# A graph-attention layer with the node tiles stationary on TensorE and the output accumulated turned

### What does this kernel compute?

```python
h = jnp.maximum(_layernorm(x, axis=-1), 0.0)          # "node"
hw = h @ W
s1, s2 = hw @ a[:256, 0], hw @ a[256:, 0]
e = jax.nn.leaky_relu(s1[:, None] + s2[None, :], negative_slope=0.01)
e = jnp.where(adj > 0, e, -9e15)
att = jax.nn.softmax(e, axis=1)
out = x + hw + att @ h
```

### What was edited?

In the matmuls the roles are exchanged: a 128x128 tile of node_hi or node_lo is stationary, 512 columns of p_hi or p_lo move, 12 matmuls a step, and the output stands turned (features on the partitions) in 4 banks. The ones columns go. ScalarE writes its weights to PSUM (`w_psum`, two banks, one buffer), where VectorE reads them; VectorE adds each masked tile to a running sum in the last two banks (`add_to_sum`); GpSimd makes p_lo, now in four buffers. At the end of a block ScalarE copies the sum tile and the four banks out, TensorE adds the sum tile over its partitions (`sum_weights`) and turns the output back in 16 transposes (`turn_out`), ScalarE scales the turned tiles (`scale_out`), and two DMAs add them to the output. For that time the first three steps of the next block run on banks 0 and 1 alone and are then made up on banks 2 and 3. The row loads move to the queue of SyncE, the adjacency loads also wait for the sum, and the weights' scale goes from 2^-1 to 2^-21. The diff, cut:

```diff
-    LS = 2
+    LS = 4
+    LATE = 3
...
+        W0, S0 = NACC, NACC + IH
+        w_psum = psum[:, W0:W0 + IH, :].rearrange("p s i -> p (s i)")
+        sum_psum = psum[:, S0:S0 + IH, :].rearrange("p s i -> p (s i)")
...
+            def refill_at(b, q, u):
+                n = b * T + q * U + 2 * u
+                sp.wait_ge(p_lo_ready, n + 2 - U)
+                sp.wait_ge(sum_done, n + 2 - U)
+                load_adj(u, b * NP + q * (U // 2) + u)
...
+            def low(step, k, free=True):
+                pool.wait_ge(p_hi_ready, step + 1)
+                if free:
+                    pool.wait_ge(step_done, step - (LS - 1))
+                nc.gpsimd.tensor_tensor(p_lo[:, k % LS, :], ring_f[:, k, :], p_hi[:, k % HS, :].bitcast(F32),
+                                        ALU.subtract).then_inc(p_lo_ready, 1)
...
+                for kf in range(KF):
+                    columns = slice(kf * P, (kf + 1) * P)
+                    pool.dma_start(out_t[:, bass.ts(b, TB), columns],
+                                   acc[:, kf, :].rearrange("p (t f) -> p t f", f=P), accum_op=ALU.add)\
+                        .then_inc(acc_stored, 16)
...
-            def weights(step, jt, k, row, free=True):
-                if free:
-                    act.wait_ge(t_ready, step - 1)
-                nc.scalar.activation(w_buf[:, k % LS, :], r_buf[:, row, :], ACT.Relu, bias=neg_f1[:, bass.ts(jt, 1)],
+            def weights(step, jt, row):
+                act.wait_ge(t_ready, step)
+                nc.scalar.activation(w_psum, r_buf[:, row, :], ACT.Relu, bias=neg_f1[:, bass.ts(jt, 1)],
                                      scale=f2[:, bass.ts(jt, 1)]).then_inc(w_ready, 1)
...
+            def copy_sums(b):
+                act.wait_ge(sum_done, (b + 1) * T)
+                act.wait_ge(sums_ready, b + 1)
+                nc.scalar.activation(sums_sb[:, :], sum_psum, ACT.Copy).then_inc(sums_copied, 1)
+            def take_out(b):
+                for bank in range(NACC):
+                    if bank < NACC - 1:
+                        act.wait_ge(acc_ready, b * (NACC - 1) + bank + 1)
                     else:
                         act.wait_ge(step_done, (b + 1) * T)
-                    if it == 0:
-                        act.wait_ge(acc_stored, 16 * (b + 1))
-                    nc.scalar.activation(acc[:, it, :], psum[:, it, 0:FD], ACT.Copy).then_inc(acc_free, 1)
...
+            def scale_out(b, part):
+                act.wait_ge(denom_ready, b + 1)
+                act.wait_ge(out_turned, 2 * b + part + 1)
+                for n in range(TB // 2):
+                    it = part * TB // 2 + n
+                    nc.scalar.activation(acc[:, :, it * P:(it + 1) * P],
+                                         psum[:, NACC // 2 + n // 2, n % 2 * F:(n % 2 + 1) * F]
+                                         .rearrange("p (k f) -> p k f", f=P),
+                                         ACT.Copy, scale=denom[:, 1, it:it + 1]).then_inc(scaled, 1)
...
-                nc.vector.scalar_tensor_tensor(out=ring_f[:, k, :], in0=w_buf[:, k % LS, :],
-                                               scalar=f1[:, bass.ts(jt, 1)], in1=ring[:, k, :], op0=ALU.add,
-                                               op1=ALU.min).then_inc(t_ready, 1)
-            def low(step, k, free=True):
-                dve.wait_ge(p_hi_ready, step + 1)
-                if free:
-                    dve.wait_ge(step_done, step - (LS - 1))
-                nc.vector.scalar_tensor_tensor(out=p_lo[:, k % LS, :], in0=ring_f[:, k, :], scalar=0.0,
-                                               in1=p_hi[:, k % HS, :].bitcast(F32), op0=ALU.max, op1=ALU.subtract)\
-                    .then_inc(p_lo_ready, 1)
...
+                nc.vector.scalar_tensor_tensor(out=ring_f[:, k, :], in0=w_psum, scalar=f1[:, bass.ts(jt, 1)],
+                                               in1=ring[:, k, :], op0=ALU.add, op1=ALU.min).then_inc(t_ready, 1)
+            def start_sum(b, k):
+                dve.wait_ge(t_ready, b * T + 1)
+                if not isinstance(b, int) or b > 0:
+                    dve.wait_ge(sums_copied, b)
+                else:
+                    dve.wait_ge(r_copied, IH)
+                nc.vector.tensor_copy(sum_psum, ring_f[:, k, :]).then_inc(sum_done, 1)
+            def add_to_sum(step, k):
+                dve.wait_ge(t_ready, step + 1)
+                dve.wait_ge(sum_done, step)
+                nc.vector.tensor_tensor(sum_psum, sum_psum, ring_f[:, k, :], ALU.add).then_inc(sum_done, 1)
+            def denominators(b, bank):
+                dve.wait_ge(sums_ready, b + 2)
+                found = psum[:, bank, 0:2 * TB].rearrange("p (t o) -> p t o", o=2)[:, :, 0]
+                nc.vector.tensor_tensor(lowest[:, :], lowest[:, :], found, ALU.min)
+                nc.vector.tensor_scalar(denom[:, 0, :], found, TINY, None, ALU.max).then_inc(sums_taken, 1)
+                dve.wait_ge(sums_taken, b + 1)
+                nc.vector.reciprocal(denom[:, 1, :], denom[:, 0, :]).then_inc(denom_ready, 1)
...
+            def features(bank):
+                return slice(bank // IH * P, (bank // IH + 1) * P)
+            def columns(bank):
+                return slice(bank % IH * 512, (bank % IH + 1) * 512)
+            def high_products(bank, jt):
+                nc.tensor.matmul(psum[:, bank, :], node_hi[:, jt, features(bank)], p_hi[:, jt % HS, columns(bank)],
+                                 start=(jt == 0), stop=False)
+                nc.tensor.matmul(psum[:, bank, :], node_lo[:, jt, features(bank)], p_hi[:, jt % HS, columns(bank)],
+                                 start=False, stop=False)
+            def low_product(bank, jt):
+                return nc.tensor.matmul(psum[:, bank, :], node_hi[:, jt, features(bank)],
+                                        p_lo[:, jt % LS, columns(bank)], start=False, stop=(jt == T - 1))
+            def step(b, jt, banks=tuple(range(NACC)), first=False):
                 if first:
-                    pe.wait_ge(half_hi_ready, b + 1)
+                    pe.wait_ge(half_hi_ready, 1)
+                    for bank in (0, 2):
+                        high_products(bank, jt)
+                    pe.wait_ge(p_hi_ready, 1)
+                    for bank in (1, 3):
+                        high_products(bank, jt)
                 else:
-                    pe.wait_ge(p_hi_ready, n + 1)
-                if last:
-                    pe.wait_ge(p_lo_ready, n + 1)
-                    for it in range(TB):
-                        high_products(it)
-                        low_product(it).then_inc(acc_ready if it < TB - 1 else step_done, 1)
-                    return
+                    pe.wait_ge(p_hi_ready, b * T + jt + 1)
+                    for bank in banks:
+                        high_products(bank, jt)
+                pe.wait_ge(p_lo_ready, b * T + jt + 1)
+                for bank in banks:
+                    mm = low_product(bank, jt)
+                return mm
+            def last_step(b, order):
+                pe.wait_ge(p_hi_ready, (b + 1) * T)
+                pe.wait_ge(p_lo_ready, (b + 1) * T)
+                for bank in order:
+                    high_products(bank, T - 1)
+                    low_product(bank, T - 1).then_inc(step_done if bank == NACC - 1 else acc_ready, 1)
+            def sum_weights(b, bank):
+                pe.wait_ge(sums_copied, b + 1)
                 for it in range(TB):
-                    if first and it == TB // 2:
-                        pe.wait_ge(p_hi_ready, n + 1)
-                    high_products(it)
-                pe.wait_ge(p_lo_ready, n + 1)
-                for it in range(TB):
-                    mm = low_product(it)
-                mm.then_inc(step_done, 1)
-            with pe.Fori(0, NB) as b:
-                for k in range(U):
-                    step(b, b * T + k, k, k, first=(k == 0))
-                with pe.Fori(1, Q - 1) as q:
-                    for k in range(U):
-                        step(b, b * T + q * U + k, q * U + k, k)
-                for k in range(U):
-                    step(b, b * T + (T - U) + k, T - U + k, k, last=(k == U - 1))
+                    mm = nc.tensor.matmul(psum[:, bank, 2 * it:2 * it + 2], sums_sb[:, it * P:(it + 1) * P],
+                                          ones[:, :], start=True, stop=True)
+                mm.then_inc(sums_ready, 1)
+            def turn_out(part, bank):
+                for n in range(TB // 2):
+                    it = part * TB // 2 + n
+                    for kf in range(KF):
+                        at = n % 2 * F + kf * P
+                        mm = nc.tensor.transpose(psum[:, bank + n // 2, at:at + P], acc[:, kf, it * P:(it + 1) * P],
+                                                 ident[:, :])
+                mm.then_inc(out_turned, 1)
...
+            def rest_of_block(b, jts):
+                for jt in jts:
+                    if jt == T - G:
```

(188 more changed lines are left out.)

207 lines of the change are left out of this document (86 added, 121 removed).

### Where does the old version spend its time?

The page is one execution under the profiler, slowest core; times in us unless marked ns, Lnnn a source line. Parts: engine busy times, 40 slices in busy tenths (PEclk is TensorE's granted clock), DMA queues, the critical chain, the costliest instruction groups (busy, mean ns, idle before and its releaser), DMA issues.

```text
span 1597.5 us, 34679 instructions
## 1 busy us (share of the span) xinstructions
PE 1549.9 (97%) x12689; PEld 1536.5 (96%) x12689; DVE 1338.3 (84%) x1437; ACT 1208.5 (76%) x1226; POOL 56.7 (4%) x42
## 2 busy tenths in 40 slices
PE   6869999999999999999999999999999999999996
PEld 5759999999999999999999999999999999999996
DVE  7958888888889888898888888798888888898885
ACT  6757777777778777787778777787777877787773
POOL 2430000000000000000000000000000000000000
PEclk9979999999999999999999999999999999999998
DMA  9755555575556555565556655575555755575552
GB/s 325 241 202 188 183 182 182 196 211 184 183 197 210 184 184 184 197 210 184 184 184 192 214 181 184 176 226 182 182 182 186 217 181 183 181 211 184 183 183 53
DMA packets 104785, 306.43 MB, mean 192 GB/s; under 512 B 5168, under 2 KB 38192, under 8 KB 104768
## 3 DMA queue, kind: packets, MB, share of 16 engines
q1 hardware_dynamic: 95392, 294.15, 53.5%
q0 software_dynamic: 9376, 12.09, 4.2%
HBM read 281.02 MB, written 25.20 MB: 192 GB/s over the span
## 4 chain that ended last, share of the span: by engine, by line
PE 94%; DMA 2%; issue 2%; DVE 1%; POOL 0%; SPq 0%; DVEq 0%; ACT 0%; POOLq 0%; ACTq 0%
PE psum L857 31%; PE psum L861 31%; PE psum L858 30%; PE psum L818 2%; DMA x_sb<-x 1%; DMA x_plus_hw<-ring 1%; DVE ring L563 0%; PE psum L808 0%; PE psum L841 0%; POOL node_lo L270 0%; DVE nrm L533 0%; SPq L191 0%; POOL out L314 0%; DVE stats L505 0%; DVE s_cols L558 0%
## 5 line engine op out<-in xcount | busy, mean ns | idle before, releaser
L857 PE MATMUL psum<-node_hi,p_hi 128*128 (+1 forms) x4096 | 1003.5, 283 | 7.4 <-POOL node_lo L270 7.4
L858 PE MATMUL psum<-node_lo,p_hi 128*128 (+1 forms) x4096 | 1002.3, 281 | 0.0
L648 DVE SCALAR_TENSOR_TENSOR p_lo<-ring,p_hi 128x1024 fp32r<-128x1024 f32 x512 | 629.1, 1229 | 209.4 <-PE psum L861 201.6
L857 PEld LDWEIGHTS psum<-node_hi,p_hi 128*128 128x128 f32 x4096 | 775.3, 189 | 7.7 <-issue 7.7
L422 ACT ACTIVATE p_hi<-ring 128x1024 fp32r<-128x1024 f32 x504 | 536.3, 1064 | 316.2 <-DVE ring L639 313.7
L858 PEld LDWEIGHTS psum<-node_lo,p_hi 128*128 128x128 f32 x4096 | 774.0, 189 | 0.0
L639 DVE SCALAR_TENSOR_TENSOR ring<-w_buf,f,ring 128x1024 f32<-128x1024 f32 x511 | 652.8, 1279 | 8.5 <-ACT w_buf L393 7.7
L393 ACT ACTIVATE w_buf<-r_buf,neg_f,f 128x1024 f32<-128x1024 f32 x511 | 629.2, 1233 | 0.0
L861 PE MATMUL psum<-node_hi,p_lo 128*128 (+1 forms) x4096 | 583.9, 283 | 0.0
L861 PEld LDWEIGHTS psum<-node_hi,p_lo 128*128 128x128 f32 x4096 | 530.0, 189 | 0.0
L818 PE MATMUL psum<-wx,r_buf 128*128 128x258 f32 x256 | 62.6, 388 | 7.7 <-DVE ring L563 6.9
(11 more groups left out here) (67 smaller groups left out, 189.8 us busy)
## 6 DMA issues: line engine op xcount, KB each, us to landing
ring<-adj_t SPq DMA_DIRECT2D x256, 1024.0 KB, 4.8
x_sb<-x SPq DMA_DIRECT2D x16, 512.0 KB, 5.7
out<-ring SPq DMA_DIRECT2D x16, 512.0 KB, 3.0
x_plus_hw<-ring SPq DMA_DIRECT2D x16, 512.0 KB, 4.0
out<-acc POOLq DMA_DIRECT2D x7, 1024.0 KB, 12.6
r_buf<-r_rows POOLq DMA_DIRECT2D x7, 512.0 KB, 3.7
out<-acc POOLq DMA_DIRECT2D x2, 512.0 KB, 6.7
wx<-w SPq DMA_DIRECT2D x1, 256.0 KB, 3.8
```

Of the source, the lines that this page charges most:

```text
L648: nc.vector.scalar_tensor_tensor(out=p_lo[:, k % LS, :], in0=ring_f[:, k, :], scalar=0.0, in1=p_hi[:, k % HS, :].bitcast(F32), op0=ALU.max ...
L857: nc.tensor.matmul(psum[:, it, 0:FD], p, hi, start=first, stop=False)
L858: nc.tensor.matmul(psum[:, it, 0:F], p, lo, start=False, stop=False)
```

### How fast was the old version?

| | |
|---|---|
| measured | 1600.77 us |
| the profiled execution (span) | 1597.5 us |
| TensorE matmul busy | 1549.9 us (97%) |
| VectorE busy | 1338.3 us (84%) |
| ScalarE busy | 1208.5 us (76%) |
| GpSimd busy | 56.7 us (4%) |
| chain that ended last, by engine | PE 94%, DMA 2%, issue 2%, DVE 1% |

### What happened to the run time?

Change in run time: +2.4%.

The changed kernel takes 1637.26 us (median of 4 runs, 1634.47 to 1638.73) against 1599.77 us before: 1.0235 times as long, 95% interval 1.0223 to 1.0247. It is 37 us slower. That is still inside the stated range of 1495 to 1640 us, at its upper end, but on the other side of the kernel before: the forecast was 1545 us, a gain of 56.

What follows compares the result with a forecast made beforehand. TensorE was taken to bound the loop at 2.70 us a step: 1600.8 - 87 + 35 (block changes) + 5 (end) = 1554 us, or 1545 us with part of the fixed cost hidden; range 1495 to 1640 us.

Steps and rivals of the forecast that it cites:

- TensorE's step of 2.70 us: Loop step on TensorE: 12 matmuls of 512 columns, each 0.213 us of columns plus 0.012 us fixed cost, 2.70 us.
- The 111 us: Time before the loop's 512 steps in the kernel before, put at some 111 us.
- TensorE still sets a step: In the loop, TensorE stays the limit at 2.70 us a step: 1382 us in all, 87 us less.
- the loop of weights, mask and two hand-offs: ScalarE and VectorE sharing one PSUM tile: 1233 + 1279 ns and two handoffs, about 2.6 us a step.
- The block change: At seven block changes, work on ScalarE and TensorE gives back some 5 us each, 35 us.
- the slack of a faster loop: Loop slack of 0.1 us a step would return most of ScalarE's 6.5 us at a block change.
- the forecast's 5 us a change: TensorE at a block change: 16 transposes about 3.5 us, sums' matmuls and waits 1.5 us.
- GpSimd keeps up: GpSimd's subtraction of 128x1024 in each step was expected to take 2.3 us and keep up.
- The feared case: Slower side: GpSimd, sharing SBUF with VectorE, needs 2.95 us a subtraction and sets the loop, 1660 us; slower 0.20.
- the last correction: Matmul fixed cost partly hidden under the longer stream, taking the forecast from 1554 us to 1545 us.

### Why was the prediction wrong?

The outcome in one sentence: the matmuls did become cheaper, but more than half of the expected gain never arrived, because ScalarE and VectorE took over as the limit, and what summing, turning and scaling the output costs them at the block changes, 59 us in all, was more than what did arrive. With the work of the seven inner block changes left out but for ScalarE's four bank copies and the output DMAs (so that those outputs are neither normalised nor turned back), the kernel took 1578.6 us: 59 us less than the changed kernel's 1637.3 and 21 less than the 1599.5 before. That 1637 us still lies inside the stated range of 1495 to 1640 is luck: the only way to a slower kernel that the forecast described was a slow GpSimd, and that did not come.

**TensorE's step of 2.70 us: right.** The forecast kept 12 ns of fixed cost a matmul beside 213 ns of columns. The trace has 0.2265 us a matmul at the full clock, 2.72 us a step, so 13 ns. Taking 9 us off the sum because part of that cost might hide under the longer stream was wrong; none of it hid. The Trainium skill, "TensorE: Matmul & The Clock Gate", section "Back-to-back issue gap", gives N/2.4 + 2.5 ns for an isolated matmul, 215.8 ns at 512 columns. This trace of fp32r matmuls, each with a weight load of its own, has 226.5 ns, and the measurement decides. The 111 us that the forecast put ahead of the loop are 2 to 3 us short of the trace of before, where TensorE's first product starts at 113.3 us; the sum does not use them.

**"TensorE still sets a step": the step that failed first.** The forecast had seen the loop of weights, mask and two hand-offs through the one PSUM buffer and put it at 2.6 us. The two durations were right, 1.22 + 1.30 us, but the two hand-offs (from the end of one engine's operation to the start of the other's) took 0.28 us instead of under 0.1, so the loop was 2.80 us, above TensorE's 2.72. Leaving VectorE's running sum out did not move it (masks 2.80 us apart still, 1629.8 us); a second weight buffer in the banks that the sum had held brought the steps to 2.72 us and the time to 1601.3. With the sum kept and the two engines' inner loops written out, masks came 2.56 us apart until TensorE limited them, and the time was 1613.5 us, 24 us less. Where the code is a loop, the trace shows a stretch of the sequencer (ACTq, DVEq, 0.06 us each) and 0.05 to 0.07 us more between semaphore and operation; in the written-out steps it is 0.02 to 0.03 us in all. That the sequencer's register work for the looped operands is what fills that time is the likely reading; the run changed the form of the loop, and did not separate address registers from wait values.

**The block change: the term mis-sized most.** The forecast counted ScalarE's 6.5 us of work and expected the slack of a faster loop to return most of it, and 5 us on TensorE, 35 us in all. But the limit was ScalarE and VectorE themselves, so nothing of their delay had slack to go to, apart from four steps at 2.56 us. And ScalarE did not only work, it waited: 2.9 us for the first turned tiles and 1.2 us for the second, in its instruction order ahead of the next weights. The cost is 7.9 us and more a change, 59 us in seven. Without that work the kernel took 59 us less. On TensorE the forecast's 5 us a change was right: with the sum left out and two weight buffers, where TensorE is the limit, a block without a DMA stall takes 5.2 us more than its 64 steps.

**GpSimd keeps up: right in the loop, wrong at the DMAs.** The feared case, a subtraction of 2.95 us beside a busy VectorE, did not come: its median is 2.41 us (before, the same operation took 2.18 us on one buffer and 2.38 on another, and the forecast used the first), it stood idle for p_hi for 212 us in all, and the slower outcome has another cause. The Trainium skill, "GPSIMD Engine Reference", section "Specifications", states that GpSimd's SBUF interfaces are shared with VectorE and contended when a VectorE instruction has two SBUF inputs or runs in a two-port mode. Here each VectorE operation of the loop has only one input in SBUF, and the trace agrees so far: GpSimd's total was 1236 us with VectorE busy for 81% of the span, and 1234 us with the sum left out and VectorE busy for 46%. The case of two SBUF inputs was not run. What the forecast left out is that GpSimd also issues the output DMAs. Before, that cost nothing, since it was busy for 4% of the span; now a 7.5 us gap between two issues stops p_lo. It happened in three of seven blocks, and with those DMAs moved to SyncE, where they stored instead of adding, the kernel took 1621.9 us, 15 us less. Why GpSimd stood there is not shown. It was between the two DMAs of the second, fourth and fifth output in each of the five traces in which GpSimd issues them, though they came at different times, up to 41 us apart.

**The account.** Forecast before the last correction 1554 us. TensorE's 2.72 for 2.70 adds 10 us, the hand-over (2.80 for 2.72) up to 41, the block changes 24 (59 for 35), the DMA stalls 15: 1644 us, against 1637 measured; the steps at 2.56 and 2.67 us return some 15 us, and the turns at 2.90 us take 8 of them back. With all three causes taken away (inner loops written out, block work left out, output DMAs by SyncE) the kernel took 1542.5 us. That this is near the forecast of 1545 is chance: the forecast's sum without its 35 us for the block changes is 1519 us, and 10 us for TensorE's step and the 13 to 14 us that the seven changes still cost, a wait of TensorE for p_lo of about 1.3 us in each among them, make up the rest.

### What carries over to other kernels?

When the engine at the limit is made 5% faster, list the period of every other loop through a single buffer, hand-offs included, to a twentieth of a microsecond: durations alone put this loop at 2.5 us, and it ran at 2.8. Work at the end of a block is free only on an engine that has slack, and an engine that waits in order for another one's result pays for the wait as well. An engine given a place in each step should be relieved of its rare long jobs, here the issue of DMAs.

### What did the runs show of the hardware that was not expected?

- The same semaphore hand-off between ScalarE and VectorE took 0.02 to 0.03 us in written-out code and 0.13 to 0.15 us in a loop whose step number is not a constant.
- GpSimd's two output DMAs, 512 KB each, took 1.56 us each to issue, but in three of seven blocks, the same three in five traces, there were 7.3 to 7.7 us between them.
- After a wait of 7.95 us TensorE ran at the lower clock level, 0.43 us for 512 columns, for some 4.5 us (at the lower level from 510.3 to 520.6 us). It also fell to that level, for 3.4 to 6.8 us, at four of the seven block changes, behind waits of TensorE of 0.8 us in one and 1.6 in three (in the other three it had waited 0.5 to 0.8 us), and those four are the changes with the longest distance between masks. The mean granted clock over the run fell from 0.990 to 0.975, and was 0.981 with the DMAs moved to SyncE.
- An fp32r matmul with its own weight load in a stream costs its columns plus 12 to 13 ns, at 256 columns as at 512.
